# Far rows of three query tiles fetched from DRAM by indirect transfers in place of one-hot matmuls

### Which function is being tuned?

```python
def attn(x, ...):                       # x: 4 sequences x 512 tokens x 128, after a layer norm
    c_kv = x @ W_dkv                    # 32 columns
    s_i = relu(einsum('bthd,bsd->bths', (x @ idx_wq), (x @ idx_wk)))
    I = einsum('bths,h->bts', s_i, idx_w)
    I = where(local, inf, I); I = where(causal, -inf, I)
    _, idx = top_k(I, 96)               # 64 local keys and 32 far ones
    key_c = (c_kv @ W_uk)[bi, idx]
    value = (c_kv @ W_uv)[bi, idx]
    key_r = _pope((x @ W_kr)[bi, idx], angles_of_rank)
    scores = (q_c . key_c + q_r . key_r) * scale
    return softmax(scores) @ value @ W_out
x = x + attn(xn, ...) * silu(ffn(xn, ...))
```

### Which lines change?

For tiles 1 to 3 the far rows no longer come from one-hot matmuls. `project` turns the indices of these tiles so that each partition holds row numbers (`slots`), and stores the table `G` to DRAM. In `bridge` POOL begins to issue indirect transfers, eight for each unit, each of which brings 128 rows of 96 floats, one to a partition; three units are issued there and the other nine in `attend`. TensorE transposes the eight blocks of a unit into PSUM, where the gather matmuls wrote before; `keep_keys` follows as before. The queries of these tiles are read in place, without the identity beside them, and the fetched rows themselves serve as values. Tile 0 keeps its one-hots. What POOL did in `attend` moves: the placing of queries (tile 0 alone now) to ScalarE, the normalising of probabilities and the zeroing of `PB` to VectorE. POOL also resets the semaphores of the fetches at the start of each sequence.

The core of the diff; what is left out are declarations and further lines of the order lists, in which `gather(n)` becomes `rows_T(n)` and `one_hots(n)` goes for n of 4 and more.

```diff
@@ -642,18 +644,18 @@
                     sp.dma_start(v[half(1), 0, i, :], v[half(0), 1, i, :]).then_inc(a.v_shifted, 16)
                     if i + 1 < TILES:
                         sp.dma_start(v[half(0), 0, i + 1, :], v[half(1), 1, i, :]).then_inc(a.v_shifted, 16)
-            for i in range(TILES):
-                if i < TILES - 1:
-                    sp.wait_ge(a.far_idx_kept, i + 1)
-                else:
-                    sp.wait_ge(a.far_idx_ready, 1)
-                sp.dma_start(k.picks[tile(i), :], k.idx_h[:, i, :]).then_inc(a.far_idx_stored, 16)
-            sp.wait_ge(a.far_idx_stored, 16 * TILES)
+            sp.wait_ge(a.far_idx_kept, 1)
+            sp.dma_start(k.picks[tile(0), :], k.idx_h[:, 0, :]).then_inc(a.far_idx_stored, 16)
+            sp.wait_ge(a.gk_soft, 1)
+            sp.dma_start(k.table[0:L, :].rearrange("(i p) c -> p i c", p=P), k.G).then_inc(a.rows_stored, 16)
+            sp.wait_ge(a.far_idx_stored, 16)
 
         @block.gpsimd
         def _(pool):
             pool.wait_ge(a.out_stored0, 16 * TILES // 2)
             pool.wait_ge(a.out_stored1, 16 * TILES // 2)
+            landed = a.rows_landed
+            nc.gpsimd.dma_reset(range(landed[0].num, landed[-1].num + 1))
             for s in a.of_attend + a.of_stores:
                 nc.gpsimd.sem_clear(s)
             nc.gpsimd.memset(v[half(0), 0, 0, :], 0.0)
...
                 else:
-                    ins = ve.tensor_copy(k.idx_h[:, i, :], idx_u[:, :])
+                    link(ve.tensor_copy(idx_f[:, :], idx_u[:, :]))
+                    link(ve.transpose(idx_s[:, :], idx_f[:, :]))
+                    ins = ve.tensor_copy(k.slots[:, i - 1, :], idx_s[:, :])
                 if i < TILES - 1:
                     ins.then_inc(a.far_idx_kept, 1)
...
+        @block.gpsimd
+        def _(pool):
+            pool.wait_ge(a.rows_stored, 16)
+            for n in range(4, 4 + BRIDGE_UNITS):
+                k.fetch_rows(n)
+
...
     idxb = k.idxb
-    onehot = sb("onehot", [P, 2, TILES, UT * FAR])
+    onehot = sb("onehot", [P, 2, UT * FAR])
     KF = sb("KF", [96, OCT, UT, FAR])
-    QX = sb("QX", [96, OCT, UT, NQ])
-    V = sb("V", [P, 2, 32, CKV])
+    QX = sb("QX", [96, 2, UT, NQ])
+    V = sb("V", [P, 32, CKV])
     J = SLOTS + FAR
     SC = sb("SC", [P, 2, HEADS, J])
 
...
 
             def gather(n):
 
-                i = n // OCT
                 reg, r = gathered(n)
                 pe.wait_ge(a.onehot_ready, n + 1)
                 r.start(pe, f"g{n}", *copied(n))
                 for e in range(2):
-                    tiles = range(i + 1) if e or not i else range(i)
-                    for j in tiles:
-                        last = mm(reg[0:96, e, :], k.G[:, j, :], onehot[:, n % 2, j, e * 512:(e + 1) * 512],
-                                  start=(j == 0), stop=(j == tiles[-1]))
+                    last = mm(reg[0:96, e, :], k.G[:, 0, :], onehot[:, n % 2, e * 512:(e + 1) * 512], start=True, stop=True)
+                last.then_inc(r.full, 1)
+
+            def rows_T(n):
+
+                reg, r = gathered(n)
+                r.start(pe, f"g{n}", *copied(n))
+                pe.wait_ge(a.rows_landed[n - OCT], 128)
+                for u in range(8):
+                    last = nc.tensor.transpose(reg[0:96, u // 4, (u % 4) * P:(u % 4 + 1) * P], k.rows[:, n - OCT, u, :], C("ident"))
                 last.then_inc(r.full, 1)
 
             def local_scores(i):
...
+                if n < OCT:
+                    pe.wait_ge(a.q_ready, n + 1)
                 for u in range(8):
                     for g in range(GR):
-                        t = 8 * g + u
-                        last = mm(reg[32 * g:32 * g + 32, u, :], keys[:, t, :], QX[:, n % OCT, t, :], start=True, stop=True)
+                        t, at = 8 * g + u, (n // OCT) * P + 32 * g + 8 * (n % OCT) + u
+                        if n < OCT:
+                            last = mm(reg[32 * g:32 * g + 32, u, :], keys[:, t, :], QX[:, n % 2, t, :], start=True, stop=True)
+                        else:
+                            last = mm(reg[32 * g:32 * g + 32, u, 0:HEADS], keys[:, GR * u + g, :], k.QS[:, :, at], start=True, stop=True)
                 last.then_inc(r.full, 1)
 
             def probs_T(i):
...
                 for t8 in range(8):
                     for qd in range(4):
                         t = 8 * qd + t8
-                        last = mm(octet_out(qd)[:, 32 * t8:32 * t8 + 32], V[:, i % 2, t, :],
+                        value = k.rows[:, OCT * (i - 1) + qd, t8, 64:96] if i else V[:, t, :]
+                        last = mm(octet_out(qd)[:, 32 * t8:32 * t8 + 32], value,
                                   PB[:, t, :, :].rearrange("p g h -> p (g h)"), start=False, stop=True,
                                   skip_group_check=True)
                 last.then_inc(rW.full, 1)
...
             far_scores(0)
             gather(3)
             far_scores(1)
-            gather(4)
+            rows_T(4)
             far_scores(2)
-            gather(5)
+            rows_T(5)
             far_scores(3)
...
@@ -1671,54 +1682,27 @@
         def _(pool):
             for s in a.of_project + a.of_latents:
                 nc.gpsimd.sem_clear(s)
-            nc.gpsimd.tensor_copy(QX[:, :, :, HEADS:].rearrange("p o t c -> p (o t) c"),
-                                  C("istack", 96).unsqueeze(1).broadcast_to([96, OCT * UT, CKV])).then_inc(a.stack_ready, 1)
-            nc.gpsimd.memset(PB[:, :, :, :], 0.0).then_inc(a.blocks_zeroed, 1)
-
-            def place_queries(n):
-
-                i, o = n // OCT, n % OCT
-                far_read(pool, n - OCT)
-                picked = k.QS[:, :, tile(i)].rearrange("p h (g o u) -> p g u h o", g=GR, u=8)[:, :, :, :, o]
-                nc.gpsimd.tensor_copy(QX[:, n % OCT, :, 0:HEADS].rearrange("p (g u) h -> p g u h", g=GR), picked).then_inc(a.q_ready, 1)
-
-            def norm_probs(i):
-                pool.wait_ge(a.jrecip_ready, i + 1)
-                nc.gpsimd.tensor_tensor(SC[:, i % 2, :, :], SC[:, i % 2, :, :],
-                                        rrec[:, i % 2, :].unsqueeze(2).broadcast_to([P, HEADS, J]), ALU.mult).then_inc(a.jnormed, 1)
-
-            place_queries(0)
-            place_queries(1)
-            place_queries(2)
-            place_queries(3)
-            place_queries(4)
-            place_queries(5)
-            place_queries(6)
-            place_queries(7)
-            norm_probs(0)
-            place_queries(8)
-            place_queries(9)
-            place_queries(10)
-            place_queries(11)
-            norm_probs(1)
-            place_queries(12)
-            place_queries(13)
-            place_queries(14)
-            place_queries(15)
-            norm_probs(2)
+            for n in range(4 + BRIDGE_UNITS, 16):
+                k.fetch_rows(n)
 
         @block.scalar
         def _(act):
             op = nc.scalar.activation
             nc.scalar.preload_act_table_set("natural_log_exp_and_others")
 
+            def place_identity():
+                op(QX[:, :, :, HEADS:].rearrange("p o t c -> p (o t) c"),
+                   C("istack", 96).unsqueeze(1).broadcast_to([96, 2 * UT, CKV]), ACT.Copy)
+
+            def place_queries(n):
+                far_read(act, n - 2)
+                picked = k.QS[:, :, tile(0)].rearrange("p h (g o u) -> p g u h o", g=GR, u=8)[:, :, :, :, n]
+                op(QX[:, n % 2, :, 0:HEADS].rearrange("p (g u) h -> p g u h", g=GR), picked, ACT.Copy).then_inc(a.q_ready, 1)
+
             def keep_values(n):
-                i, o = n // OCT, n % OCT
                 reg, r = far_bank(n)
                 act.wait_ge(r.full, r.nth(f"fs{n}"))
-                if o == 0 and i >= 2:
-                    act.wait_ge(rW.full, rW.nth(f"pv{i - 2}"))
-                op(V[:, i % 2, 8 * o:8 * o + 8, :], reg[:, :, HEADS:], ACT.Copy).then_inc(a.vfar_ready, 1)
+                op(V[:, 8 * n:8 * n + 8, :], reg[:, :, HEADS:], ACT.Copy).then_inc(a.vfar_ready, 1)
 
             def exps(i):
                 act.wait_ge(a.bias_ready, i + 1)
...
@@ -1741,30 +1725,23 @@
                                   heads[:, j::4, :, :], ACT.Copy)
                 last.then_inc(a.oT_ready, 1)
 
+            place_identity()
+            place_queries(0)
+            place_queries(1)
             keep_values(0)
+            place_queries(2)
             keep_values(1)
+            place_queries(3)
             keep_values(2)
             keep_values(3)
             exps(0)
-            keep_values(4)
-            keep_values(5)
-            keep_values(6)
             copy_PT(0)
-            keep_values(7)
             copy_OT(0)
             exps(1)
-            keep_values(8)
-            keep_values(9)
-            keep_values(10)
             copy_PT(1)
-            keep_values(11)
             copy_OT(1)
             exps(2)
-            keep_values(12)
-            keep_values(13)
-            keep_values(14)
             copy_PT(2)
```

(75 more changed lines are left out.)

### What did one profiled run look like?

One profiled execution on the slowest core, in us unless ns is written; L12 is line 12 of the kernel. 1 busy time (PEld: TensorE's weight loads), 2 busy tenths in 40 slices (PEclk: granted clock), 3 DMA queues, 4 the chain that ended last, 5 costly groups with the idle time before them and its releaser, 6 DMA issues. The chain is left out here.

```text
span 1238.0 us, 26354 instructions
## 1 busy us (share of the span) xinstructions
PE 999.3 (81%) x10548; PEld 504.0 (41%) x10548; DVE 727.6 (59%) x1347; ACT 522.3 (42%) x1500; POOL 328.0 (26%) x262
## 2 busy tenths in 40 slices
PE   3889877987598987897678898788868889779885
PEld 2253433534335352443333535344333444434443
DVE  2636956844362895774436398577543449668543
ACT  1365662223436575041245646513233656532224
POOL 0323803210032470311013165032103317322100
PEclk9999988999799998898879999899978999989997
DMA  7010113100010012210001000221000100032000
GB/s 275 1 31 9 24 35 86 54 29 4 7 26 6 9 23 62 81 40 20 4 7 31 1 18 16 69 77 36 21 3 7 32 9 19 23 80 67 27 12 8
DMA packets 51078, 42.99 MB, mean 35 GB/s; under 512 B 6081, under 2 KB 43457, under 8 KB 50625
## 3 DMA queue, kind: packets, MB, share of 16 engines
q1 hardware_dynamic: 50944, 41.16, 12.2%
HBM read 26.33 MB, written 1.18 MB: 22 GB/s over the span
## 5 line engine op out<-in xcount | busy, mean ns | idle before, releaser
L1508 PE MATMUL PS<-onehot,GW 128*96 128x512 f32 x544 | 262.3, 630 | 33.0 <-DVE onehot L1796 33.0
L1805 DVE TENSOR_TENSOR KF<-PS,rots 96x1024 f32<-96x1024 f32 x64 | 77.9, 1218 | 140.5 <-PE PS L1508 140.3
L1508 PEld LDWEIGHTS PS<-onehot,GW 128*96 128x96 f32 x544 | 88.3, 171 | 163.6 <-issue 123.7
L1721 ACT ACTIVATE V<-PS 128x256 f32<-128x256 f32 x64 | 24.5, 383 | 277.9 <-PE PS L1532 277.6
L787 ACT ACTIVATE S<-PS,nmax 128x128 f32<-128x128 f32 x256 | 90.1, 397 | 7.7 <-DVE nmax L1025 7.4
L1687 POOL TENSOR_TENSOR SC<-SC,jrec 128x1280 f32<-128x1280 f32 x12 | 32.1, 2675 | 202.2 <-DVE jrec L1851 202.2
L698 POOL TENSOR_TENSOR kN<-pa,pb 128x512 f32<-128x512 f32 x32 | 40.7, 1273 | 149.0 <-DVE pa L1008 149.0
L702 POOL TENSOR_TENSOR S<-S,rrec 128x1024 f32<-128x1024 f32 x32 | 60.7, 1898 | 63.2 <-DVE rrec L1030 63.2
L1683 POOL COPY QX<-QS 96x256 f32<-96x256 f32 x64 | 45.5, 731 | 117.7 <-PE PS L1532 117.7
L432 PE MATMUL PS<-hT,wts 128*128 128x512 f32 x128 | 72.0, 646 | 5.1 <-ACT hT L765 4.0
L775 ACT ACTIVATE sq<-PS 128x512 f32<-128x512 f32 x64 | 38.1, 595 | 83.2 <-PE PS L433 62.5
(11 more groups left out here) (227 smaller groups left out, 1886.0 us busy)
## 6 DMA issues: line engine op xcount, KB each, us to landing
idxb<-idx_scratch SPq DMA_DIRECT2D x32, 256.0 KB, 3.3
xn<-idx_scratch SPq DMA_DIRECT2D x32, 256.0 KB, 3.4
v<-v SPq DMA_DIRECT2D x56, 128.0 KB, 2.3
QS<-qa SPq DMA_DIRECT2D x64, 64.0 KB, 2.0
consts<-consts_dram SPq DMA_DIRECT2D x1, 2691.5 KB, 9.0
wts<-weights_dram SPq DMA_DIRECT2D x1, 2560.0 KB, 18.9
QS<-q_loc SPq DMA_DIRECT2D x8, 256.0 KB, 3.5
x_next<-x_dram SPq DMA_DIRECT2D x5, 256.0 KB, 4.4
```

What stands on the lines that cost most here:

```text
L1508: last = mm(reg[0:96, e, :], k.G[:, j, :], onehot[:, n % 2, j, e * 512:(e + 1) * 512], start=(j == 0), stop=(j == tiles[-1]))
L1805: ve.tensor_tensor(keys, reg[0:96, :, :].rearrange("p a (t r) -> p (a t) r", r=FAR), k.rank_tab.unsqueeze(1).broadcast_to([96, UT, FAR]), ...
```

### How long did it take before?

| what | us |
|---|---|
| time, median of 3 executions (lowest to highest) | 1244.63 (1239.26 to 1244.71) |
| the profiled execution's own time | 1239.9 |
| its span in the profile | 1238.0 |
| TensorE matmuls busy | 999.3 (81% of the span) |
| VectorE busy | 727.6 (59%) |
| ScalarE busy | 522.3 (42%) |
| GpSimd busy | 328.0 (26%) |
| gather matmuls (line 1508), all four sequences | 262.3 |
| one-hot compares (line 1796), all four sequences | 61.7 and 58.8 (two index buffers) |

### What did the forecast say?

POOL's 96 transfers per sequence were to set the pace: 168.2 + 115 + 3 = 286 us for the last rows, the tail about 14 us earlier, 56 us over four sequences. Forecast 1185 us, between 1115 and 1285 us.

### Did it help?

The edit cost 0.91% of the run time.

| | us |
|---|---|
| time before, median of 4 (lowest to highest) | 1242.95 (1239.26 to 1244.71) |
| time after, median of 4 (lowest to highest) | 1253.88 (1253.36 to 1254.23) |
| ratio, 95% interval | 1.0091 (1.0065 to 1.0118) |
| span of the profiled execution, before and after | 1238.0 and 1251.5 |

The change makes the kernel 0.9% slower, though TensorE lost 125 us of busy time (999.3 to 874.3). These lines of the page after (busy time and mean ns of one, then the idle time before and what ended it) show the new costs: the busiest group is now POOL's issuing of fetches, and TensorE's transposes wait for them.

A forecast was written before the change was run, and what follows sets the result against it.

The forecast's parts named there:

- POOL takes over the pace from TensorE: In attend, POOL's 96 indirect transfers for each sequence, one behind the other, were to set the pace instead of TensorE's gathers.
- most of this time leaves TensorE: In attend, eight transposes taking 1.06 us replace each gather; most of 3 to 7 us per unit, 12 units, leaves TensorE.
- the sum for the last rows: Start in bridge at 168.2 us, plus 115 and 3 us, puts the last rows in attend at 286 us.
- the break in the row: Between bridge and attend: the sum 168.2 + 115 + 3 us held no term for a pause in POOL's transfers.
- The price of a transfer: POOL's indirect transfer was estimated at 1.2 us, twice SP's plain transfer of 0.63 us, for forming 128 row addresses.
- The delays by VectorE: VectorE in POOL's way was one possible reason, in the slower case, for a transfer of 1.5 us.
- counter-case: Transfers cost POOL 1.5 us, from addresses or VectorE; last rows at 315 us, time about 1300 us; slower had chance 0.25.
- off the path: ScalarE and VectorE take over POOL's few operations, and VectorE loses most compares; this was not to affect the time.
- The start and the landing: POOL's fetches start near 168.2 us, when bridge begins; the sum adds 3 us after the 115 us of transfers.
- the forecast gain of 14 us for each sequence: Last rows transposed by 287.5 us, so attend's tail starts about 14 us before 301.4 us; four sequences give 56 us.
- The break-even of 1.30 us for each transfer: POOL has 125 us for 96 transfers if the last rows come by 293.5 us, when the last gather began.

### Why was the prediction wrong?

The prediction was a gain of 56 us, to 1185 us. The measured 1253.9 us lies inside its wide range, 1115 to 1285 us, but on the other side of the time before (1242.95 us).

The main cause of the outcome: with the change the end of every sequence is set by POOL, which issues 96 indirect transfers one behind the other, in bridge and in attend, the stage behind it, and this row of transfers takes 132.7 to 133.9 us, gap and delays included, or 1.40 us for each transfer in the first sequence. It began at 169.1 us and gave the last rows at 304.8 us, where the last one-hot gather had ended at 301.4 us. Leaving out one transfer in eight made the kernel 58.1 us faster than with the change (1195.8 us), and leaving out half made it 198.6 us faster (1055.3 us), with the same instructions on the other engines. Moving POOL's semaphore clears behind its fetches, which leaves every transfer as it was, made it 17.9 us faster (1235.9 us).

The step that POOL takes over the pace from TensorE was right. TensorE's transposes wait 39.0 us for rows in the first attend, in the place of gathers that took TensorE 2.8 us each in tile 1, 4.5 us in tile 2 and 6.2 to 8.0 us in tile 3. That most of this time leaves TensorE holds as well: in the run with half of the transfers, where TensorE waits only 4.7 us for rows in the first attend, the kernel is 187 us under its time before (1242.3 us in that comparison), about 47 us for each sequence. So much is there to be had once rows come fast enough, and POOL's row hides all of it.

The step that failed is the sum for the last rows, which took the start of bridge, 96 transfers at the estimated price without a break, and their landing: "168.2 + 115 + 3 = 286 us". They were there at 304.8 us, 18.6 us later, by four terms, of which the break in the row, put at nothing without a reason, is the largest:

- The price of a transfer. It was put at 1.2 us, an estimate from a plain transfer that SyncE issues in 0.63 us. It is 1.24 us: 0.94 us busy and 0.30 us between two. That term was nearly right, and is worth 119.0 - 115 = 4 us.
- The break in the row. The sum let POOL issue straight through the barrier between bridge and attend. In fact there are 9.3 us between the last fetch of bridge and the first of attend, of which 9.0 us come on top of the ordinary distance. The larger part was POOL's own: it cleared 72 semaphores there before it issued the next fetch. With the clears placed behind the fetches the gap was 3.65 us, and the kernel was 0.46% (0.26 to 0.67%) under the kernel before. So this one misplaced piece of POOL work is the difference between a small loss and a small gain. The row of before in which POOL's first operation in attend came at 202.79 us, while TensorE had started at 197.78 us, showed those 5 us already, and the prediction read it only as idle time.
- The delays by VectorE, which the prediction named as part of its strongest counter-case and left out of its own sum: 5.6 us in the first sequence, 20.0 us over all four. Transfers that begin during a VectorE operation with two operands in SBUF take up to 2.17 us in place of 0.94 us; in the first sequence 4.7 of the 5.6 us came beside such operations. The longest hold, 2.17 us, came beside the normalising of probabilities, which the change itself moved from POOL to VectorE and which the prediction counted as off the path; it held two transfers in each sequence, 1.5 us in the first and 6.0 us over all four. With the rope products of bridge taking one operand from PSUM instead, the delays fell to 11.1 us and the kernel took 1249.5 us.
- The start and the landing. The first transfer began at 169.1 us, 0.9 us later than assumed, and the last rows were usable 1.7 us after POOL had issued them, 1.3 us sooner than assumed. Behind this sum, the last unit's transposes took 1.92 us where 1.06 us was read from the trace before.

The four terms are 4.0 + 9.0 + 5.6 + 0.9 - 1.3 = 18.2 us of the 18.6. They turn the forecast gain of 14 us for each sequence into a loss of 4.8 us in the first, and 13.5 us of span in all. The break-even of 1.30 us for each transfer was near: with the clears behind the fetches the first row took 128.5 us, 1.34 us for each transfer, and the kernel was just under its time before. But it was compared with the price of one undisturbed transfer. The price with all that interrupts the row is 133.9 / 96 = 1.40 us.

The counter-case of the prediction (a transfer of 1.5 us, a time of about 1300 us) had the right direction and, of its two reasons, the smaller one: VectorE did get in the way, but the undisturbed transfer was not dearer, and the larger loss was the break at the barrier, which it did not name.

Two other explanations were tried and fell. Attend starts 7.7 us later than before, because the barrier waits for the fetches of bridge; with one more unit fetched in bridge it started another 11.7 us later, and the kernel took 1257.0 us against 1253.9, where a loss of that size in each sequence would have made some 1300. And the mean granted clock of TensorE in attend up to the last rows fell from 0.95 to 0.69, with transposes mostly at the lower of its two levels (1.2 GHz) behind the waits of 2.7 to 7.1 us (1.67 to 1.92 us for the eight of a unit, where others took 1.08 us); with matmuls that fill the waits the clock was 0.87 and the time 1252.9 us, no different from the change alone. So the clock is low there because TensorE waits, and a faster TensorE still waits for POOL. That run left the last unit of each sequence at the lower level, so what the clock costs behind the last rows was not tried; the tail from there to the next sequence took 34.7 us, and 35.2 us before the change.

What stays open is the 3.65 us that POOL still loses at the barrier, and the reason of the up to 1.9 us by which the stretch from the end of one row of transfers to the start of the next differs, within an execution (172.7 us and 171.1 us with the change) and between executions.

### What carries over to other kernels?

When work moves from a busy engine to one that issues transfers in software, add up that engine's whole row, with the barriers, the housekeeping and the operations of other engines that hold it, and compare this sum with the break-even, not the price of one transfer. An idle stretch of an engine at a stage's start is not free until it is known what its sequencer does there, since semaphore clears don't show as busy time. To see whether an engine's row is the bound, leave out one eighth of it: if the end moves by the same amount (here 14.5 us for each sequence, where POOL's row became 15.1 us shorter), it is.

### What did the hardware show?

An indirect transfer of 128 rows of 384 bytes held POOL for 0.94 us, and the next one began 0.30 us later; its rows landed 2.5 us (median) after it was issued.

A VectorE operation with two operands in SBUF held a transfer that began during it: of 37 such transfers with the change 25 were held, and each of them ended 0.82 us (within 0.01 us) after the operation did; the other 12 began in the operation's first 0.01 us or in its last 0.1 us and took 0.94 or 0.95 us. The longest case took 2.17 us, beside a product of 1.49 us that had begun 0.15 us earlier. Beside a product of 1.23 us that had begun 0.21 us earlier a transfer took 1.84 us, and 0.94 us with one of the product's operands in PSUM. Operations with one operand in SBUF could hold a transfer too: one that began 0.27 us into a one-hot compare of 0.74 us took 1.29 us. The Trainium skill says in "SBUF — State Buffer", section "Who interferes with whom", that a VectorE instruction with two SBUF inputs contends with a GpSimd instruction that reads SBUF; that agrees with these two runs (1.84 us and 0.94 us), in which the transfers read their row numbers from SBUF. The same section reports that a `tensor_tensor` was not seen to stall a transfer from GpSimd; for indirect transfers the 1.84 us against 0.94 us here say otherwise, and the measurement decides.

Clearing 72 semaphores took POOL about 5.6 us (the gap of 9.29 against 3.65 us), some 78 ns each, with nothing recorded as busy.
